# Attention in two graph layers: the low query parts as two half-array products, and the split of the weights shared by two engines

## The edit

A function of its own, `paired_attention`, takes the place of `attention` in the usual path. A low query product now uses 64 rows of the array: rows 0 to 63 with the high key parts for queries 0 to 511, and rows 64 to 127, with a second copy of the high key parts, for queries 512 to 1023. The product of low key parts with low query parts is no longer formed. ScalarE writes columns 0 to 639 of the high half itself, by a second exponential of the same scores, and VectorE rounds the other 384. Exponentials and halves have four buffers, the score of a tile is issued three tiles ahead of its output, the 32 key tiles of an item are written out in TensorE's program, and the output copies signal bank by bank. The parts of the new function that are left out here (the loads, the waits for them, the end of an item on VectorE) are as in the function before.

```diff
+def paired_attention(nc, sh, maskD, d, c, scale, flag):
+
+    NT, H, dh, N, VC, QB, QS = sh.NT, sh.H, sh.dh, sh.N, sh.VC, sh.QB, sh.QS
+    NI = sh.NB * H
+    OB = 3
+    NOB = -(-QS // OB)
+    HD = QS // 2
+    MC = 4
+    MT = NT // MC
+    LAG = 3
+    EB = 4
+    CA = 640
+    MASK_INC = 16
+    ITEM_INC = 16 * 7
+    assert QB == 1024 and NT % EB == 0 and NI % 2 == 0
...
+        ks = s.sb("ks", [P, 2, N], F16)
+        kd = s.sb("kd", [P, 2, N], F16)
+        qa = s.sb("qa", [P, 2, QB], F16)
+        qb = s.sb("qb", [P, 2, QB], F16)
+        e = s.sb("e", [P, EB, QB], F32)
+        phi = s.sb("phi", [P, EB, QB], F16)
+        plo = s.sb("plo", [P, EB, QB], F16)
+        psS = s.ps("psS", [P, 2, QB])
+        psO = s.ps("psO", [P, NOB, 512])
...
+                parts = [(ks[0:dh, k, :], d.khi[hrows, :]), (ks[dh:P, k, :], d.klo[hrows, :]), (kd[dh:P, k, :], d.khi[hrows, :])]
+                parts += [(q[r:r + dh, k, :], of[hrows, qcols]) for q, of in ((qa, d.qhi), (qb, d.qlo)) for r in (0, dh)]
...
+        @block.tensor
+        def _(pe):
+            pe.sem_inc(applied, EB)
+
+            def score(it, kt, k, first):
+                g = it * NT + kt
+                cols = slice(kt * P, (kt + 1) * P)
+                par = kt % 2
+                if not first:
+                    pe.wait_ge(exp_done, g - 1)
+                if kt % MT == 0:
+                    pe.wait_ge(mask_in[kt // MT], (it // H) * MASK_INC + MASK_INC)
+                halves = [slice(f * 512, (f + 1) * 512) for f in range(2)]
+                for q in halves:
+                    nc.tensor.matmul(psS[:, par, q], ks[:, k, cols], qa[:, k, q], start=True, stop=False, skip_group_check=True)
+                for f, q in enumerate(halves):
+                    nc.tensor.matmul(psS[:, par, q].rearrange("p (q n) -> p q n", n=P), c.mask_ident[:],
+                                     mask[:, f * HD:(f + 1) * HD, cols], start=False, stop=False, skip_group_check=True)
+                for r, (keys, q) in enumerate(zip((ks, kd), halves)):
+                    rows = slice(r * dh, (r + 1) * dh)
+                    mm = nc.tensor.matmul(psS[:, par, q], keys[rows, k, cols], qb[rows, k, q], start=False, stop=True, skip_group_check=True)
+                mm.then_inc(scored, 1)
+
+            def apply(it, kt, k):
+                g, x, first = it * NT + kt, kt % EB, kt == 0
+                pe.wait_ge(lo_done, g + 1 + EB)
+                if first:
+                    pe.wait_ge(v_in[k], (it - k) * 8 + 16)
+                for q in range(QS):
+                    if first and q % OB == 0:
+                        pe.wait_ge(o_copied, it * NOB + q // OB + 1)
+                    o_cols = psO[:, q // OB, (q % OB) * VC:(q % OB + 1) * VC]
+                    qc = slice(q * P, (q + 1) * P)
+                    nc.tensor.matmul(o_cols, phi[:, x, qc], v[:, k, kt * VC:(kt + 1) * VC], start=first and q % OB == 0, stop=False, skip_group_check=True)
+                    mm = nc.tensor.matmul(o_cols[:, 0:dh + 1], plo[:, x, qc], v[:, k, kt * VC:kt * VC + dh + 1], start=False, stop=False, skip_group_check=True)
+                mm.then_inc(applied, 1)
+
+            def begin(it, k):
+                pe.wait_ge(item_in[k], (it - k) * (ITEM_INC // 2) + ITEM_INC)
+
+            def step(i, last):
+                for k in range(2):
+                    it = 2 * i + k
+                    for kt in range(NT):
+                        ahead = kt + LAG
+                        if ahead < NT:
+                            score(it, ahead, k, False)
+                        elif not (last and k == 1):
+                            if ahead == NT:
+                                begin(it + 1, 1 - k)
+                            score(it + 1, ahead - NT, 1 - k, False)
+                        apply(it, kt, k)
+
+            begin(0, 0)
+            for kt in range(LAG):
+                score(0, kt, 0, kt < 2)
+            in_pairs(pe, NI // 2, step)
+
+        @block.scalar
+        def _(act):
+            act.sem_inc(o_copied, NOB)
+
+            def weigh(it, kt, x):
+                g, par = it * NT + kt, x % 2
+                act.wait_ge(scored, g + 1)
+                act.wait_ge(lo_done, g + 1)
+                nc.scalar.activation(e[:, x, :], psS[:, par, :], ACT.Exp, scale=scale / W_SCALE).then_inc(high_done, 1)
+                act.wait_ge(applied, g + 1)
+                nc.scalar.activation(phi[:, x, 0:CA], psS[:, par, 0:CA], ACT.Exp, scale=scale / W_SCALE).then_inc(exp_done, 1)
+
+            def step(i, last):
+                for k in range(2):
+                    it = 2 * i + k
+                    weigh(it, 3, 3)
+                    with act.Fori(1, NT // EB) as j:
+                        for x in range(EB):
+                            weigh(it, EB * j + x, x)
+                    if not (last and k == 1):
+                        for x in range(LAG):
+                            weigh(it + 1, x, x)
+                    act.wait_ge(applied, (it + 1) * NT + EB)
+                    act.wait_ge(o_read, it + 1)
+                    for b in range(NOB):
+                        q0, q1 = b * OB, min(QS, b * OB + OB)
+                        nc.scalar.activation(o[:, k, q0:q1, :], psO[:, b, 0:(q1 - q0) * VC].rearrange("p (q c) -> p q c", c=VC), ACT.Copy).then_inc(o_copied, 1)
+
+            for x in range(LAG):
+                weigh(0, x, x)
+            in_pairs(act, NI // 2, step)
+
+        @block.vector
+        def _(dve):
+            dve.sem_inc(lo_done, EB)
+            dve.sem_inc(o_read, 2)
+
+            def split(it, kt, x):
+                g = it * NT + kt
+                dve.wait_ge(high_done, g + 1)
+                dve.wait_ge(applied, g + 1)
+                nc.vector.tensor_copy(phi[:, x, CA:QB], e[:, x, CA:QB]).then_inc(rest_done, 1)
+                dve.wait_ge(rest_done, g + 1)
+                dve.wait_ge(exp_done, g + 1)
+                nc.vector.tensor_tensor(plo[:, x, :], e[:, x, :], phi[:, x, :], ALU.subtract).then_inc(lo_done, 1)
+
+            def step(i, last):
+                for k in range(2):
+                    it = 2 * i + k
+                    split(it, 3, 3)
+                    with dve.Fori(1, NT // EB) as j:
+                        for x in range(EB):
+                            split(it, EB * j + x, x)
+                    if not (last and k == 1):
+                        for x in range(LAG):
+                            split(it + 1, x, x)
+                    dve.wait_ge(o_copied, (it + 2) * NOB)
+                    inv = oinv[:, ds(it, 1), :].rearrange("p o q -> p (o q)")
+                    nc.vector.reciprocal(inv, o[:, k, :, dh]).then_inc(chain, 1)
+                    nc.vector.tensor_tensor(onum[:], o[:, k, :, 0:dh], o[:, k, :, dh + 1:VC], ALU.add).then_inc(o_read, 1)
+                    dve.wait_ge(chain, it + 1)
+                    dve.wait_ge(o_read, it + 3)
+                    dve.wait_ge(att_out[k], (it - k) * 8 + 16)
+                    nc.vector.tensor_tensor(att[:, k], onum[:], inv.unsqueeze(2).broadcast_to([P, QS, dh]), ALU.mult).then_inc(att_ready, 1)
+                    dve.wait_ge(att_ready, it + 1)
+                    dve.sem_inc(waited, 1)
+
+            for x in range(LAG):
+                split(0, x, x)
+            in_pairs(dve, NI // 2, step)
...
         qkv(nc, sh, x1D, wq, wk, wv, wo, wo16, mv1, d, c)
-        attention(nc, sh, maskD, d, c, scale, "at", False, flag1)
+        paired_attention(nc, sh, maskD, d, c, scale, flag1)
```

More of the change, by code:

```diff
@@ L1522, in _, with load, load_mask, step @@
                 raise_flag(nc, dve, link, good[:].rearrange("p a n -> p (a n)"), bad, flag, bad_ready, bad_spread)
+def paired_attention(nc, sh, maskD, d, c, scale, flag):
[12 more added lines that the diff above has]
+    assert QB == 1024 and NT % EB == 0 and NI % 2 == 0
+    with ExitStack() as ctx:
+        s = Scope(nc, ctx, "at")
+        mask = s.sb("mask", [P, QS, N], F16)
+        ks = s.sb("ks", [P, 2, N], F16)
+        kd = s.sb("kd", [P, 2, N], F16)
+        v = s.sb("v", [P, 2, NT * VC], F16)
+        qa = s.sb("qa", [P, 2, QB], F16)
[3 more added lines that the diff above has]
+        plo = s.sb("plo", [P, EB, QB], F16)
+        o = s.sb("o", [P, 2, QS, VC], F32)
+        onum = s.sb("onum", [P, QS, dh], F32)
+        oinv = s.sb("oinv", [P, NI, QS], F32)
+        good = s.sb("good", [P, 2, NI * QS], F32)
+        bad = s.sb("bad", [P, 3], F32)
+        att = s.sb("att", [P, 2, QS, dh], F32)
+        psS = s.ps("psS", [P, 2, QB])
+        psO = s.ps("psO", [P, NOB, 512])
+        mask_in = [s.sem(f"mask_in{m}") for m in range(MC)]
+        item_in = [s.sem(f"item_in{k}") for k in range(2)]
+        v_in = [s.sem(f"v_in{k}") for k in range(2)]
+        scored = s.sem("scored")
+        exp_done = s.sem("exp_done")
+        high_done = s.sem("high_done")
+        rest_done = s.sem("rest_done")
+        lo_done = s.sem("lo_done")
+        applied = s.sem("applied")
```

(68 more changed lines are left out.)

## The program it belongs to

```python
def _L1_gnn_ref(node_matrix, adjacency_matrix, Wks, Wqs, Wvs, Wo):
    n, kd = node_matrix.shape[0], Wks.shape[-1]
    eye = jnp.eye(n)
    adj = jnp.maximum(adjacency_matrix, eye)
    q = jnp.einsum('nd,hdk->hnk', node_matrix, Wqs)
    k = jnp.einsum('nd,hdk->hnk', node_matrix, Wks)
    v = jnp.einsum('nd,hdk->hnk', node_matrix, Wvs)
    scores = jnp.einsum('hqk,hmk->hqm', q, k) * kd ** (-0.5)
    scores = scores + 0.01 * eye - 1e16 * (1.0 - adj)
    att = jax.nn.softmax(scores, axis=-1)
    return jnp.einsum('hqm,hmk,hko->qo', att, v, Wo)

h = relu(layernorm(x)); x = x + _L0_gnn_ref(h, adj, ...)   # layer 0: graph attention by node values
h = relu(layernorm(x)); x = x + _L1_gnn_ref(h, adj, ...)   # layer 1
```

## Where the time went without the edit

| what | value |
|---|---|
| time, median of 3 runs | 3243.62 us (3243.5 to 3245.21) |
| span of the profiled execution | 3241.0 us |
| TensorE products, share of the span | 3063.5 us, 95% |
| VectorE | 2441.9 us, 75% |
| ScalarE | 1415.7 us, 44% |
| granted TensorE clock in the attention stage (1200 to 3100 us) | 1.00 of full speed |

### One profiled run, no edit

How to read it: one execution, slowest core, us unless ns; L and a number is a source line. 1 busy time by engine, 2 the same in 40 slices (tenths; PEclk the granted TensorE clock), 3 DMA queues, 4 the chain that set the end, 5 groups by cost and what they waited for, 6 DMA issues and landing times. The chain is left out here.

```text
span 3241.0 us, 82426 instructions
## 1 busy us (share of the span) xinstructions
PE 3063.5 (95%) x30384; PEld 2019.0 (62%) x30384; DVE 2441.9 (75%) x2874; ACT 1415.7 (44%) x1592; POOL 39.3 (1%) x57
## 2 busy tenths in 40 slices
PE   5979999969996999999999999999999999999989
PEld 2568888854443666666666666666666666666644
DVE  5533343433333999999999999999999999999964
ACT  3622222223332555555555555555555555555531
POOL 0000000010000000000000000000000000000000
PEclk9989999989998999999999999999999999999989
DMA  3056666653326211212221112411121322111135
GB/s 120 0 212 232 231 233 228 227 177 120 120 88 197 60 36 36 71 36 90 85 63 44 36 36 54 156 36 36 50 57 36 113 68 65 36 36 36 39 139 176
DMA packets 128533, 316.92 MB, mean 98 GB/s; under 512 B 43168, under 2 KB 67744, under 8 KB 112096
## 3 DMA queue, kind: packets, MB, share of 16 engines
q1 hardware_dynamic: 116224, 268.80, 26.5%
q0 software_dynamic: 12256, 47.45, 4.4%
HBM read 232.26 MB, written 83.95 MB: 98 GB/s over the span
## 5 line engine op out<-in xcount | busy, mean ns | idle before, releaser
L1453 ACT ACTIVATE at_e<-at_psS 128x1024 f32<-128x1024 f32 x1024 | 1048.2, 1024 | 1026.4 <-PE at_psS L1389 974.3
L1489 DVE TENSOR_TENSOR at_plo<-at_e,at_phi 128x1024 f16<-128x1024 f32 x1024 | 1254.7, 1225 | 35.0
L1400 PE MATMUL at_psO<-at_v,at_phi 128*128 (+1 forms) x8192 | 854.1, 221 | 34.8 <-DVE at_plo L1489 26.2
L1400 PEld LDWEIGHTS at_psO<-at_v,at_phi 128*128 128x128 f16 x8192 | 736.5, 97 | 181.6 <-issue 68.4
L1401 PE MATMUL at_psO<-at_v,at_plo 128*128 (+1 forms) x8192 | 826.4, 193 | 0.0
L1385 PE MATMUL at_psS<-at_qa,at_ks 128*128 128x512 f16 x2048 | 776.8, 379 | 26.1 <-DMA at_qb<-q_low 24.9
L1401 PEld LDWEIGHTS at_psO<-at_v,at_plo 128*128 128x128 f16 x8192 | 727.8, 98 | 110.9
L1385 PE MATMUL at_psS<-at_qb,at_ks 128*128 128x512 f16 x2048 | 777.0, 379 | 0.0
L1487 DVE CAST at_phi<-at_e 128x1024 f16<-128x1024 f32 x1024 | 712.2, 696 | 79.1 <-ACT at_e L1453 25.4
L1389 PE MATMUL at_psS<-at_mask,all_mask_ident 128*128 (+1 forms) x2048 | 609.9, 379 | 0.0
L585 PE MATMUL ga_psO<-l_emx,ga_colsT 128*128 128x260 f16 x4096 | 459.0, 273 | 0.0
(11 more groups left out here) (112 smaller groups left out, 1116.5 us busy)
## 6 DMA issues: line engine op xcount, KB each, us to landing
ga_rows<-in_adj SPq DMA_DIRECT2D x32, 2048.0 KB, 8.7
at_v<-v_parts SPq DMA_DIRECT2D x32, 1032.0 KB, 8.1
mask_tiles<-ga_mask SPq DMA_DIRECT2D x32, 1024.0 KB, 10.5
at_mask<-mask_tiles POOLq DMA_DIRECT2D x16, 2048.0 KB, 8.8
at_ks<-k_high SPq DMA_DIRECT2D x32, 512.0 KB, 5.2
at_ks<-k_low SPq DMA_DIRECT2D x32, 512.0 KB, 6.9
v_parts<-qkv_v SPq DMA_DIRECT2D x64, 129.0 KB, 2.0
l0v_xm<-in_x SPq DMA_DIRECT2D x8, 1024.0 KB, 5.4
```

Of the source, the lines that this page charges most:

```text
L1400: nc.tensor.matmul(o_cols, phi[:, par, qc], v[:, k, ds(kt * VC, VC)], start=first and q % OB == 0, stop=False, skip_group_check=True)
L1453: nc.scalar.activation(e[:, par, :], psS[:, par, :], ACT.Exp, scale=scale / W_SCALE).then_inc(exp_done, 1)
L1489: nc.vector.tensor_tensor(plo[:, par, :], e[:, par, :], phi[:, par, :], ALU.subtract).then_inc(lo_done, 1)
```

## Expected

TensorE was taken to bound attention: an item falls from 65.2 to 32 x 1.77 + 0.8 = 57.5 us, 32 x 7.7 = 246 us less; minus 30 us leaves 216 us, so 3028 us, range 2995 to 3140.

## Measured

Change in run time: +1.5%.

The kernel after the change takes 3294.43 us (3288.66 to 3295.17, 4 runs) against 3243.56 us before; the ratio is 1.0152, 95% interval 1.0138 to 1.0166. It is 51 us slower, where 216 us less were forecast.

A forecast was written before the change was run, and what follows sets the result against it.

The forecast's parts named there:

- The two half-array products side by side would cost one: Attention key tile, TensorE: both low half-array products stream together as about one, 0.21 us less, 1.77 us per tile.
- The change between whole and half array would cost 0.03 us per tile: Attention key tile, TensorE: second half's start and whole/half change take 0.03 us per tile off the gain, 30 us.
- An empty array at each change as the strongest way to slower: Attention key tile, TensorE: array empties at both changes, 0.17 us each against 0.21 gained, about 3330 us; slower 0.08.
- ScalarE and VectorE would keep up: Attention key tile: VectorE about 1.6 us, ScalarE at most 1.75 us, both under TensorE's 1.77 us.
- An item's end would cost 0.6 to 1.0 us: End of each attention item: output copies behind two exponentials hold the next outputs, 0.6 to 1.0 us per item.

## Looking back

### Why the prediction was wrong

216 us less were forecast and 51 us more were measured. Most of the missing 267 us, 195 us, is the key tile (the work on 128 keys, 1024 of them in all), which did not get shorter; that the time rose is due to TensorE's key loop written out, the main cause of the slowdown. In the changed kernel TensorE's program for a pair of items (64 key tiles) stands in one loop body. After each of the 14 jumps back to its start TensorE stands still for 3 to 6 us in which the profile shows nothing that it waits for, and behind 11 of them the granted clock is 0.50 to 0.72 of full speed on average over the next 6 us. An item with a jump takes 69.1 us on average, one without takes 64.06 us, so the jumps cost 14 x 5.0 = 70 us. Written out in the kernel before, with nothing else changed, the loop brought the kernel to 3291.78 us against 3244.2 us, ratio 1.0151, and the whole change has 1.0152. With 12 tiles of program in the place of 32 per item (whole-array low products, the rest of the change kept) the pauses went, an item took 64.7 us in the place of 66.4, and the kernel 3251.13 us, of which 17.3 us are one early wait for masks that came with that loop. The Trainium skill, Runtime: NRT & Kernel Launch, Instruction fetch mechanics, says that a taken branch to a target outside the instructions at hand forces a fetch before execution goes on; the trace agrees, with 126 instruction transfers from 1600 to 2800 us after the change and none before. The prediction did not price the written-out loop at all; this is the step that turned no gain into a loss.

- *The two half-array products side by side would cost one.* Right: they start within 0.01 us of each other.
- *The change between whole and half array would cost 0.03 us per tile.* This is the step of the sum that failed. It costs 0.10 us ahead of the pair and 0.10 us behind it, 0.20 us per tile, against 0.21 us gained. A tile took 1.99 us where 1.80 was taken, and 0.19 x 1024 = 195 us of the forecast gain never came. With whole-array low products in the changed kernel the time was 3296.04 us, against 3294.43 us with the halves. With the pair issued twice the tile grew by 0.21 us, its streaming alone. With the pairs of two tiles next to each other, so that half the changes remain, the tile fell to 1.89 us and the program to 3202.02 us.
- *What happens at a change.* The weight loads show it in part: between like products the next weights are in 0.2 us ahead, at a change they come only 0.01 us before their product. The Trainium skill, TensorEngine Tiling (Array Packing), Key Properties, says that a change of tiling mode drains the engine; the trace fits that, with 0.10 us lost each way, but does not show the draining itself. Whether the emptying or the late weight load is the 0.10 us was not separated.
- *An empty array at each change as the strongest way to slower, at 0.17 us each, about 3330 us.* A price at each change is what the runs show, but its size was too large; alone it made the halves worth nothing, not slower. That the forecast of this way lies near the measured time is luck: it left out the jumps, and its own terms (0.13 us x 1024 more, 1.0 us less at each of 32 items' ends) add up to about 3343 us.
- *ScalarE and VectorE would keep up.* Right: 1024 + 699 ns and 1225 + 362 ns per tile, both waiting.
- *An item's end would cost 0.6 to 1.0 us.* Too much: without a jump it costs about 0.3 us (64.06 us less 32 tiles of 1.992 us), where it was 65.25 - 32 x 1.996 = 1.4 us before. The short waits at an item's end, which before cost TensorE 25.5 us for VectorE and 8.3 us for ScalarE's copies from 1130 to 3160 us, shrank to 0.4 us. Outputs three tiles behind, four buffers and copies that signal bank by bank came together, and their shares were not separated.

The sum with measured terms, from 216 us of forecast gain: 195 us less for the tile; 70 us less for the 14 jumps; 15 us more, as the item's end costs 0.3 and not 0.8 us; 9 us less from the first layer's attention to the first output copy; 13 us less in the first layer. That is 56 us slower, and 51 were measured. The last two terms are differences of the two profiles, put in and not explained. Of the 9 us, TensorE waited 27.6 us in the place of 24.9 for the first item's loads (seven in the place of six) and 3.8 us in the place of 1.2 for a mask; the rest was not taken apart.

What stays open is the first layer, whose instructions nobody touched. Its last attention product came at 694.5 us before and 707.3 us after, and at 693.5, 693.6, 700.2, 705.3, 706.5 and 721.6 us in the six other kernels. It waits for the loads of the adjacency (landing in 9.5 us after and 8.7 us before, median). With one profile of each kernel it is not shown whether this time belongs to the program or to the execution, and its cause was not found; the 12.8 us of it are a quarter of the slowdown in the profiled executions.

### What to carry to other kernels

Half-array products pay by the run and not by the product: put enough of them next to each other that the streaming they save is well above the two changes around them (0.20 us here, one 512-column slot). Writing a loop out is not free when an outer loop jumps back over it: compare the instruction transfers and the idle time right after the jump, and keep the body small enough that it is not fetched anew (here 64 and 40 key tiles of program in the body were too many and 24 were not).

### What the runs showed of the hardware that was not expected

- A change between products of 128 and of 64 rows cost 0.10 us at a granted clock of 1.00, in each direction, and weights were not loaded ahead across it (0.01 us before their product, 0.22 us between like products); two pairs of halves in a row follow each other after 0.23 us.
- A jump back over 64 or 40 written tiles brought a pause of 2.3 to 6.6 us, longest (4.4 to 6.6 us) when 2 MB mask loads shared the time; one over 24 tiles (in loops) brought none beyond 0.5 us. The loop of 40 was still refetched (91 instruction transfers from 1600 to 2800 us, 126 with 64 tiles), so here the body had to get under a limit; where it lies between 24 and 40 tiles was not measured.
